# A two-layer language tower on one core: PSUM banks, tile order and engine placement in its quantised feed-forward, and its last two phases under one block

**Trace summary.** The page is one execution under the profiler, slowest core; times in us unless marked ns, Lnnn a source line. Parts: engine busy times, 40 slices in busy tenths (PEclk is TensorE's granted clock), DMA queues, the critical chain, the costliest instruction groups (busy, mean ns, idle before and its releaser), DMA issues. The chain is left out here.

```text
span 2035.7 us, 36734 instructions
## 1 busy us (share of the span) xinstructions
PE 1767.9 (87%) x11506; PEld 1313.5 (65%) x11506; DVE 1348.0 (66%) x4576; ACT 1217.6 (60%) x3343; POOL 485.8 (24%) x716
## 2 busy tenths in 40 slices
PE   6999999999999999699999899999966647784665
PEld 4788888888888888456665577777642336663343
DVE  5566666666666666334231688888858868985996
ACT  3555555555555555322222798998966626662997
POOL 6222222222222221210000343333310052221222
PEclk9999999999999999889999999999989879997888
DMA  8100000000000000140000000000000000000000
GB/s 204 23 1 1 0 1 0 1 0 1 0 1 0 1 0 1 37 182 0 1 1 0 1 1 0 0 0 0 0 1 1 1 1 1 0 1 1 21 32 32
DMA packets 17211, 27.93 MB, mean 14 GB/s; under 512 B 3024, under 2 KB 13904, under 8 KB 16720
## 3 DMA queue, kind: packets, MB, share of 16 engines
q1 hardware_dynamic: 15568, 22.53, 3.1%
q0 software_dynamic: 1536, 4.20, 1.4%
HBM read 22.52 MB, written 4.19 MB: 13 GB/s over the span
## 5 line engine op out<-in xcount | busy, mean ns | idle before, releaser
L505 ACT ACTIVATE t_pr<-t_sm,t_nmx 128x256 f32<-128x256 f32 x512 | 253.2, 496 | 88.9 <-DVE t_nmx L366 88.9
L366 DVE CUSTOM_DVE_ANT_0 t_sm<-t_ring,t_mask 128x256 f32<-128x256 f32 x512 | 181.5, 420 | 149.7 <-issue 99.6
L258 PE MATMUL t_ring<-t_xT,t_wqk 128*128 128x256 f32 x1024 | 233.7, 382 | 0.7 <-ACT t_xT L522 0.7
L258 PEld LDWEIGHTS t_ring<-t_xT,t_wqk 128*128 128x128 f32 x1024 | 191.1, 192 | 24.8 <-ACT t_xT L522 1.1
L514 ACT ACTIVATE t_at<-t_ring,t_bv 128x256 f32<-128x256 f32 x128 | 53.7, 471 | 255.5 <-PE t_ring L303 255.5
L383 DVE TENSOR_SCALAR t_pr<-t_pr,t_rsu 128x256 f32<-128x256 f32 x512 | 147.0, 351 | 4.5
L899 ACT ACTIVATE m_hid<-m_psH,m_bias 128x512 f32<-128x512 f32 x64 | 44.0, 688 | 177.0 <-PE m_psH L821 177.0
L1579 ACT ACTIVATE r_pr<-r_sm,r_nmx 128x256 f32<-128x256 f32 x256 | 130.3, 509 | 14.5 <-DVE r_nmx L1453 14.5
L821 PE MATMUL m_psH<-m_xT,m_w 128*128 128x512 f32 x256 | 124.0, 608 | 8.1 <-ACT m_xT L891 8.1
L528 ACT ACTIVATE t_pT<-t_ring 128x512 f32<-128x512 f32 x256 | 129.3, 582 | 0.0
L278 PE MATMUL t_ring<-t_qk 64*128 64x256 f32 x1024 | 128.1, 389 | 1.0 <-DVE t_qk L375 1.0
(11 more groups left out here) (290 smaller groups left out, 4040.1 us busy)
## 6 DMA issues: line engine op xcount, KB each, us to landing
out_dram<-b_res SPq DMA_DIRECT2D x16, 256.0 KB, 2.1
m_w<-in_mlp_W_dram SPq DMA_DIRECT2D x2, 1024.0 KB, 6.2
m_braw<-in_ter_w_dram SPq DMA_DIRECT2D x2, 1024.0 KB, 13.6
t_tokb<-in_tok_x_dram SPq DMA_DIRECT2D x1, 1920.0 KB, 13.8
t_wqk<-in_tok_Wq_dram SPq DMA_DIRECT2D x4, 256.0 KB, 4.4
t_wqk<-in_tok_Wk_dram SPq DMA_DIRECT2D x4, 256.0 KB, 4.9
t_wv<-in_tok_Wv_dram SPq DMA_DIRECT2D x4, 256.0 KB, 5.3
t_wo<-in_tok_Wo_dram SPq DMA_DIRECT2D x1, 1024.0 KB, 8.0
```

The costliest lines, as they stand in the source:

```text
L258: m = pe.matmul(out[:, j * T:(j + 1) * T], wqk[:, u, j, k, i * P:(i + 1) * P], xT[:, k, :], start=(k == 0), stop=(k == KB - 1))
L366: m = dve.tensor_tensor_reduce(sm[:, i, j, :], ps_in[:, t * T:(t + 1) * T], mask[:, par, t, :], -1.0, UNSET, ALU.add, ALU.min, nmx[:, i, j ...
L505: m = nc.scalar.activation(pr[:, par, i, j, :], sm[:, i, j, :], ACT.Exp, bias=nmx[:, i, j:j + 1], scale=-1.0, accum_out=su[:, i, j:j + 1])
```

**Old kernel.**

- median of 3 runs: 2032.65 us (2031.38 to 2035.42)
- the profiled execution: 2037.43 us, span 2035.7 us
- PE / VectorE / ScalarE / GpSimd busy: 87% / 66% / 60% / 24%

**Reference program.**

```python
# quantised feed-forward (704 hidden channels, padded to 6 blocks of 128)
def _act_fake_quant(x, clip_factor):
    scale = jax.nn.sigmoid(clip_factor) * jnp.max(jnp.abs(x)) / QMAX     # one maximum over ALL of x
    return jnp.clip(_ste_round(x / scale), -QMAX - 1.0, QMAX) * scale
# hidden = silu(xq @ w_gate.T) * (xq @ w_up.T);  y = quant(hidden) @ w_down.T
# recurrence: shift-and-mix, key * value, decaying scan over time, receptance, group norm, out projection
# ternary feed-forward (256 -> 1024 -> 256): rmsnorm, 8-bit rows, ternary weights, gelu between
```

**Modification.** Stage one of the quantised feed-forward: `psG` and `psU` have three banks each and rotate by `n % 3`; ScalarE scales single tiles (one after each of the silus 2 to 5 of a group) instead of four at once after silu 4; VectorE quantises the next group after product 1 (and its reduction) instead of after product 0; the first group is scaled, rounded and clipped tile by tile. Stage two: the first group is rounded and clipped in four pieces; VectorE adds to `H`, and GpSimd has nothing left to do. The recurrence and the ternary feed-forward are issued in one block, `last_block`, without a barrier between them; the ternary one's first three turns are woven into the recurrence's last three. The power over the variances is done in two parts: 24 columns once the recurrence's turn 15 is issued, 8 columns at its end. In the recurrence's turn, the back transposes of sequence b move from the end of turn b to turn b + 1, between keys and values; ScalarE takes the keys out before `affine`; GpSimd serves the output's norm first.

```diff
-            psG = pw("psG", [P, 2, W], F32)
-            psU = pw("psU", [P, 2, W], F32)
+            psG = pw("psG", [P, 3, W], F32)
+            psU = pw("psU", [P, 3, W], F32)
...
                             if m == 3 and not last:
                                 turn(g + 1)
-                            need(pe, hid_ready, n - 1)
+                            need(pe, hid_ready, n - 2)
...
                             if m == 3 and not last:
                                 turned(g + 1, 1 - slot)
-                            if m == 4 and g + 2 < GROUPS:
-                                scaled_rows(g + 2)
+                            if m > 1 and g + 2 < GROUPS:
+                                scaled_rows(g + 2, (m - 2,))
 
                     act.wait_ge(ready, 1)
-                    scaled_rows(0)
-                    scaled_rows(1)
+                    scaled_rows(0, range(GT))
                     turned(0, 0)
+                    scaled_rows(1, (0, 1))
...
                         for m in range(IB):
                             hidden(g, m)
-                            if m == 0 and not last:
+                            if m == 1 and not last:
                                 quantise(g + 1)
...
-                @block.gpsimd
-                def _(pool):
-                    for g in range(GROUPS):
-                        pool.wait_ge(sc_done, g + 1)
-                        pool.tensor_tensor(H[:, g * GT:(g + 1) * GT, :], H[:, g * GT:(g + 1) * GT, :], scaled[:, :, :],
-                                           ALU.add).then_inc(r_done, 1)
...
+                    def residual(g):
+
+                        dve.wait_ge(y_done, g + 1)
+                        need(dve, summed, g)
+                        for t in range(GT):
+                            i = dve.tensor_tensor(scaled[:, t, :], psD[:, g % 2, t, :], drow2[:, :], ALU.mult)
+                        i.then_inc(sc_done, 1)
+                        dve.wait_ge(sc_done, g + 1)
+                        h = H[:, g * GT:(g + 1) * GT, :]
+                        dve.tensor_tensor(h, h, scaled[:, :, :], ALU.add).then_inc(summed, 1)
...
+def last_block(nc, sem, H, out, k):
...
+        AHEAD, BEHIND, LEAD = 4, 2, 3
+        def turns(recur, think, at_lead=None, at_end=None):
             for b in range(-AHEAD, B + BEHIND):
+                recur(b)
+                if at_lead is not None and b == B + BEHIND - LEAD:
+                    at_lead()
+                if at_end is not None and b == B + BEHIND - 1:
+                    at_end()
+                if b >= B + BEHIND - LEAD:
+                    think(b - B - BEHIND)
+            for u in range(B + 1):
+                think(u)
...
+            @block.gpsimd
+            def _(pool):
+                recur = rec["gpsimd"](pool)
+                x_roots, think = ter["gpsimd"](pool)
+                turns(recur, think, lambda: x_roots(0), lambda: x_roots(1))
...
-        phase(recurrence, H, k)
-        phase(ternary_mlp, H, out, k)
+        phase(last_block, H, out, k)
```

More of the change, by code:

```diff
@@ L1708, in turned, with scaled_rows @@
                         nc.scalar.activation(xT[:, slot, :, :], psX[:, :, :], ACT.Copy).then_inc(xt_ready, 1)
[L1710 to L1712 removed]
+                    def scaled_rows(g, tiles):
+                        if g:
+                            act.wait_ge(x_chain, g + GT - 1)
+                        for t in tiles:
                             c = g * GT + t
[L1714 to L1716 removed]
+                            nc.scalar.activation(xq[:, t, :], H[:, c, :], ACT.Identity, bias=nmr[:, c:c + 1],
+                                                 scale=rinv[:, c:c + 1]).then_inc(xq_ready, 1)
                     def group(g, slot, last):
@@ L1738, in quantise @@
                     def quantise(g):
[L1740 to L1744, removed]
+                        for n, t in enumerate(range(GT) if g == 0 else (slice(0, GT),)):
+                            done = n + 1 if g == 0 else g + GT
+                            dve.wait_ge(xq_ready, n + 1 if g == 0 else GT * (g + 1))
+                            need(dve, xi_ready, done - 1)
+                            dve.tensor_scalar(xr[:, t, :], xq[:, t, :], MAGIC, -MAGIC, ALU.add, ALU.add).then_inc(x_chain, 1)
+                            dve.wait_ge(x_chain, done)
+                            need(dve, xt_done, g)
+                            dve.tensor_scalar(xi[:, t, :], xr[:, t, :], QMAX, -QMAX - 1, ALU.min, ALU.max).then_inc(xi_ready, 1)
                     def hidden(g, m):
@@ L1808, in clip @@
                     def clip(g):
[L1810 to L1816, removed]
+                        for n, t in enumerate(pieces(g)):
+                            done = n + 1 if g == 0 else g + first
+                            dve.wait_ge(rounded, done)
+                            need(dve, y_done, g - 2)
+                            q = hq[:, g % 3, :, t]
+                            dve.tensor_scalar(q, hid[:, :, g * W:(g + 1) * W][:, :, t], MAGIC + QMAX, -MAGIC, ALU.min, ALU.add
+                                              ).then_inc(clipped, 1)
+                            dve.wait_ge(clipped, done)
+                            dve.tensor_scalar(q, q, -QMAX - 1, None, ALU.max).then_inc(hq_ready, 1)
+                    def residual(g):
[7 more added lines that the diff above has]
+                        dve.tensor_tensor(h, h, scaled[:, :, :], ALU.add).then_inc(summed, 1)
                     clip(0)
@@ L1822, in _ @@
                             clip(g + 2)
[L1823 to L1827, removed]
+                        residual(g)
                 @block.scalar
@@ L1832, in _ @@
                     for g in range(GROUPS):
-                        h = hid[:, :, g * W:(g + 1) * W]
-                        nc.scalar.activation(h, h, ACT.Identity, bias=magic[:, :], scale=ix[:, :]).then_inc(rounded, 1)
+                        for t in pieces(g):
+                            h = hid[:, :, g * W:(g + 1) * W][:, :, t]
+                            nc.scalar.activation(h, h, ACT.Identity, bias=magic[:, :], scale=ix[:, :]).then_inc(rounded, 1)
                 @block.tensor
@@ L1842, in _ @@
                     for g in range(GROUPS):
-                        pe.wait_ge(hq_ready, g + 1)
+                        if g:
+                            pe.wait_ge(hq_ready, g + first)
                         need(pe, sc_done, g - 1)
                         for t in range(GT):
+                            if g == 0:
+                                pe.wait_ge(hq_ready, t + 1)
                             for m in range(IB):
@@ new lines, in recurrence, with staged, gpsimd, inverse_deviation @@
+def recurrence(nc, sem, ctx, H, k, banks):
+    sb = lambda name, shape, dt: ctx.enter_context(nc.sbuf_tensor("l_" + name, shape, dt))
+    s_ = lambda name: sem("l_" + name)
+    ident, w, wo, vec, rest, decays, mhalf = (k[n] for n in ("ident", "lw", "lwo", "lvec", "rest", "decays", "mhalf"))
+    st = sb("st", [P, NT, 6], F32)
+    mv = sb("mv", [P, NT, 2], F32)
+    rs = sb("rs", [P, NT], F32)
+    nm = sb("nm", [P, NT], F32)
+    xn = sb("xn", [P, NT, D], F32)
+    xs = sb("xs", [P, 2, KB, T + 1], F32)
+    pm = sb("pm", [P, 2, 3, KB, T], F32)
+    xm = sb("xm", [P, 3, KB, T], F32)
+    key = sb("key", [P, KB, T], F32)
+    kv = sb("kv", [P, KB, T], F32)
+    state = sb("state", [P, KB, T], F32)
+    mix = sb("mix", [P, KB, T], F32)
+    o = sb("o", [P, KB, T], F32)
+    st2 = sb("st2", [P, NT, 6], F32)
+    mv2 = sb("mv2", [P, NT, 2], F32)
+    rs2 = sb("rs2", [P, NT], F32)
+    nm2 = sb("nm2", [P, NT], F32)
+    on = sb("on", [P, NT, D], F32)
+    oT = sb("oT", [P, KB, T], F32)
+    st3 = sb("st3", [P, NT, 6], F32)
+    xc = sb("xc", [P, NT, D], F32)
+    psX, psK, psV, psR = (banks["early"][:, i, :].rearrange("p (k t) -> p k t", k=KB) for i in range(4))
+    psO, psY = (banks[n][:, :].rearrange("p (t d) -> p t d", t=NT) for n in ("O", "Y"))
+    psB = banks["B"][:, :].rearrange("p (k t) -> p k t", k=KB)
+    consts, seam, seam2 = (s_(n) for n in ("consts", "seam", "seam2"))
+    var, rstd, xn_ready, xt_done, xs_ready, pm_ready = (s_(n) for n in ("var", "rstd", "xn_ready", "xt_done", "xs_ready", "pm_ready"))
+    xm_ready, k_done, v_done, r_done, key_ready = (s_(n) for n in ("xm_ready", "k_done", "v_done", "r_done", "key_ready"))
+    kv_ready, state_ready, mix_ready, o_ready, ot_done = (s_(n) for n in ("kv_ready", "state_ready", "mix_ready", "o_ready", "ot_done"))
+    var2, rstd2, on_ready, ob_done, ob_ready, y_done, res = (s_(n) for n in ("var2", "rstd2", "on_ready", "ob_done", "ob_ready", "y_done", "res"))
+    d_stat, d_stat2, d_stat3, surveyed, xc_ready, peaked = (s_(n) for n in ("d_stat", "d_stat2", "d_stat3", "surveyed", "xc_ready", "peaked"))
+    def staged(stage, n):
+        if 0 <= n < B:
+            stage(n)
+    def gpsimd(pool):
+        pool.memset(xs[:, :, :, 0:1], 0.0).then_inc(consts, 1)
```

(221 more changed lines are left out.)

693 lines of the change are left out of this document (241 added, 452 removed).

**Outcome.** The kernel needs nearly the same time, 0.2% more.

The changed kernel takes 2039.30 us (median of 11 runs, 2037.79 to 2040.67) against 2035.42 us (11 runs, 2031.38 to 2037.02) of the kernel before: a ratio of 1.002, 95% interval 1.0012 to 1.0028. It is slower by 0.2%, about 4 us. The profiled execution has a span of 2037.8 us, 2.1 us more than before.

What follows compares the result with a forecast made beforehand. The prediction took VectorE to set the pace wherever the change acts. Stage two 8 us off, seam 8 us off and stage one 1 us worse sum to 15 us off, 2017.5 us, range 2009 to 2024 us.

Steps and rivals of the forecast that it cites:

- Stage one, forecast 1 us worse: Quantised feed-forward, first stage: period rises from 10.25 to some 10.6 us, about 3 us more, against 2 us saved.
- the path from the quantised tokens to the silu of the fourth pair: Stage one: transposes, gate product and silu take about 1.9 us after `xi`, where VectorE has 0.7 us of work.
- the 2 us that the start was to save: Start of stage one: 2 us saved, set against about 3 us more over the groups.
- Stage two, forecast 8 us off: Second stage: freeing VectorE from GpSimd's addition saves 3.5 us over five groups and about 4.5 us at the end.
- the addition on VectorE: Stage two: addition costs an estimated 1.3 us, the second clip pass falls back to 0.96; 0.7 less per group.
- The last three groups: End of stage two: they no longer wait 2.5 us each for GpSimd and pay 1.3 each, about 4.5 us less.
- cutting the first group into pieces: Start of stage two: the pieces gain nothing, since ScalarE's rounding paces the second group.
- The seam, forecast 8 us off: Between recurrence and ternary feed-forward: most work after the barrier now hides, first ternary product some 8 us earlier.
- the power over 24 columns: Seam: some 4.2 us by proportion, makes VectorE and through it TensorE wait before the recurrence's last sequence is finished.
- the moved transposes: Recurrence: the reordered transposes fill idle TensorE time, a change of 0.
- The strongest way to the other side: Late `xi` costs 14 us, early power cancels the seam's saving; with stage two's 8 us off, about 2039 us.
- "within 0.2%" and "slower": Whole kernel: outcomes given chances of 0.04 for within 0.2% and 0.02 for slower, beside 0.94 for faster.

**Why the prediction of 15 us faster was wrong.**

**The main cause of the measured time** is one line of stage one: VectorE quantises the next group of tokens after the second product of a group instead of after the first. TensorE's transposes of those tokens stand in its fixed order ahead of the fourth pair of products, so TensorE waits for them (3.0 to 3.9 us) and falls to the slow clock, and VectorE in turn waits 2.1 to 2.3 us for the fourth pair, in all seven groups that have a next one. Stage one takes 101.15 us instead of 90.62. With this line alone taken back, the changed kernel takes 2019.42 us instead of 2039.30; with it alone put into the kernel before, that takes 2047.28 instead of 2035.39 us. These are 20 and 12 us for the same line. In the kernel before, VectorE also waits up to 1.39 us a group for ScalarE, which scales four tiles at one go. Beside the late quantising, the rest of the change shortens stage one by only 1.8 us (102.99 to 101.15), beside the early one by 9.6 (90.62 to 81.06): in the kernel before with the late line, the new wait is over 2.2 us in three groups and 1.2 to 1.7 in the other four.

**Stage one, forecast 1 us worse, measured 10.5 worse.** The mechanism was foreseen: the late quantising, the transposes queued ahead, VectorE short of work. What failed is the size of two terms. The first is the path from the quantised tokens to the silu of the fourth pair, priced at 1.9 us, which against 0.7 us of VectorE's own work leaves a wait of 1.2 us and, in the prediction's sum, a period of 10.6 us. Measured are 2.97 us from the end of the quantising to VectorE's multiply (1564.90 to 1567.87), waits of 2.10 to 2.31 us, and periods of 11.24 to 11.82 us. The 1.9 us are right at the fast clock: in the kernel before with the late line, the one group that stays at the fast clock takes 1.87 us (1601.44 to 1603.31) and waits 1.21 us for silu, while groups of the same run at the slow clock wait 2.25 us for the up product. So the slow clock costs VectorE about 1.1 us a group; by an estimate from these rows, 16.0 us for the seven measured waits less seven times 1.21, that is 7.5 us. On TensorE itself the transposes and the product pair take 2.72 us after the pause of 3.77 us (1565.04 to 1567.76), and 1.46 us in the run that quantises early, after a pause of 1.82 us (1555.58 to 1557.04). That a wait of TensorE also reprices the work behind it was left out of the sum. The Trainium skill, page "TensorE: Matmul & The Clock Gate", section "HAM oscillation — how this bites in real kernels", describes a loop in which every step waits (there for a DMA), drops to the lower clock and starts cold again; this trace agrees, with a granted clock of 0.75 to 0.84 over the six periods and 1.06 us for a product that takes 0.59 at the fast clock.

The second term is the 2 us that the start was to save, of which 0.16 came. The two together are 7.5 and 1.8, or 9.3 of the 9.5 us by which this stage was missed.

Where the 10.5 us lie: up to VectorE's first multiply the stage is 0.16 us shorter. Behind it, seven new waits for TensorE add 16.0 us, and the waits for silu fall from 9.0 to 3.0 us; the remaining 0.7 us is not assigned. At the start, VectorE's first multiply comes 11.25 us after the stage begins, where it was 11.41: ScalarE's copy of the first transposes begins 1.15 us earlier in the stage (7.14 us after its start, not 8.29), but the scaling of two more tiles (1.08 us) now stands between that copy and ScalarE's table load (1.28 us) and first silu.

**Stage two, forecast 8 us off, measured 6.6 off.** The mechanism held. GpSimd's addition had held up VectorE's second clip pass, 0.96 us alone and 3.00 beside it; with the addition on VectorE (forecast 1.3 us, measured 1.23) a group takes 5.25 us instead of 6.02, which is 3.9 us over five groups. The last three groups gave 3.5 us. The prediction had 4.5 for them, which its own terms do not give: three waits of 2.5 us less three additions of 1.3 are 3.6. Lost to the forecast are also 0.8 us at the start: cutting the first group into pieces was priced at nothing, but ScalarE finishes rounding group 1 later than when it rounds group 0 in one piece, so that VectorE's work on group 1 starts 8.80 us after the stage's first instruction instead of 7.97.

How the second pass was held up can be read in the timeline of GpSimd in the kernel before:

```profile
1621.29 3.81 POOL L1793 TENSOR_TENSOR H<-H,q_scaled 128x1024 f32<-128x1024 f32 x1 [106.52 <-DVE q_scaled L1826]
...
1655.32 2.34 POOL L1793 TENSOR_TENSOR H<-H,q_scaled 128x1024 f32<-128x1024 f32 x1 [1.60 <-DVE q_scaled L1826]
```

Undisturbed, the addition takes 2.34 us. The first one begins at 1621.29, while VectorE's first pass runs from 1621.13 to 1622.88, and ends at 1625.10, 2.2 us after that pass; VectorE's second pass, from 1622.91 on, ends at 1625.91, 0.8 us after the addition. Within 0.15 us, both durations are what results if each engine stood still until the other's instruction had ended and then took its undisturbed time, 2.34 and 0.96 us. The Trainium skill, page "SBUF — State Buffer", section "Who interferes with whom", says that a VectorE instruction in a two-port mode and a GpSimd instruction share one pair of ports, and that the later one "fully blocks"; these rows agree.

**The seam, forecast 8 us off, measured 2.7 off.** The wait was foreseen (the power over 24 columns, forecast 4.2 us, measured 4.18, makes VectorE and through it TensorE wait), its price was not. TensorE had the new phase's first transposes, which wait for that power, in its order ahead of the last sequence's back transposes. These stood 6.4 us with their input ready, and after that pause the output product took 3.78 us, where it takes 1.99 without the pause. With the ternary transposes put behind the last sequence's work on TensorE, and nothing else changed, the same distance falls from 28.64 to 22.10 us and the kernel takes 2031.94 us. So the merged block could save 9.2 us of the 31.33 that the seam took, and its order on one engine gave 6.5 of them back. The changes inside the recurrence, the moved transposes among them, together cost and brought nothing, as forecast: 184.29 us before, 184.17 after.

**The sum.** Forecast -8, -8 and +1; measured -6.56, -2.69 and +10.53, which gives +1.3 us; the other stretches of the two profiled runs add -1.12, -0.12 and +2.06, and the spans differ by 2.1. The medians are 4 us apart, while single runs of the kernel before scatter from 2031.3 to 2038.1 us. The strongest way to the other side that the prediction named, the late tokens costing 2 us a group and the early power eating the seam's gain, with stage two alone left over, is what happened in kind: the stage-one loss was 10.5 us instead of 14 and the seam kept 2.7 us. That its 2039 us is the measured time is luck, for its terms sum to 6 us worse from 2032.65 us, the median of three runs, and the kernel before took 2035.42 us over 11. The outcomes "within 0.2%" and "slower" together had been given 6 chances in 100. Every wait in them had been read from the order of the code, and they deserved more.

What stays open: how much the third banks bring by themselves, and the single tiles without them. Neither was run alone. Nor does any run show why TensorE's clock falls in one group and not in another with the same pause.

**What to carry to other kernels.**

In a pipeline whose engines work in fixed orders, look at each engine's queue for the first instruction that needs the delayed data and at what stands behind it; moving the producer one step earlier was worth 20 us here and moving the consumer one step later 14 us, on a 101 us stage. Added buffers and finer pieces did not hide the wait: the third banks and the single tiles together brought 1.8 us beside it and 9.6 without it. Price the work behind a new TensorE pause at both clocks: the slow one made VectorE's wait 2.25 us instead of 1.21. When two phases are merged, put the new phase's prologue behind the old phase's last item on an engine where the prologue waits for something; on TensorE, the one engine where this was tried, it took 6.5 us off the seam.

**What the runs showed of the hardware that was not expected.**

- TensorE's granted clock after a pause: with 3.0 to 3.9 us of standing before the transposes, it was slow behind the pause in all seven groups (1.06 us for a product, the level of 1.2 GHz, against 0.59 at 2.4 GHz). With some 2.03 us of standing and the transposes one product later, it fell in four groups of seven and not in three; with 1.94 us, in the kernel before with the late line, the last group stayed fast and the five others with that pause did not. The length of the one pause does not tell by itself.
- Here the slow clock cost time only where another engine waited for its work: a period at 0.82 took 9.57 us where VectorE had two products and a reduction in hand, as long as one at 1.00.
- A blocked pair of instructions is stretched on both engines: GpSimd's addition took 3.8 us beside VectorE's clip passes and 2.34 alone, VectorE's second pass 3.00 and 0.96.
- The power on GpSimd costs by the column: mostly 0.71 us for 2 columns, 1.64 for 8, 4.18 for 24, 5.45 for 32, so about 0.16 us a column on top of 0.4, an estimate from these four.
